# The norm stage of a graph network: score dots with the weights stationary, and the turned stores issued by ScalarE

### Which function is being tuned?

```python
def _layernorm(x, axis=-1, eps=1e-05):
    m = jnp.mean(x, axis=axis, keepdims=True)
    v = jnp.var(x, axis=axis, keepdims=True)
    return (x - m) / jnp.sqrt(v + eps)
...
h = jnp.maximum(_layernorm(x, axis=-1), 0.0)
# in the first layer, with atom = h:
feat_align = jnp.concatenate([atom[src], atom[dst]], axis=-1)
s = feat_align @ W_align.T + b_align       # W_align is 1 x 512
...
gh = atom @ W_hh.T + b_hh                  # reads h turned, features on partitions
```

### What does the change do?

The weights become the stationary operand. `halves` is now a tile of 256 columns for each half of the features, zero but for columns 126 and 127. A window of 128 columns of it, shifted by two for each group, puts the two weights of group q into columns 2q and 2q+1. The moving operand is the turned group, 512 columns. The products of 64 groups are added up in one PSUM bank (two banks for 98 groups), and are copied out once, at the end of the stage, then turned by TensorE and spread into `terms`. TensorE's loop over the groups is written out in full. The stores of the turned h are issued by ScalarE, two groups late, behind the store of h. The loads of the weights wait for the memset of their tile.

```diff
@@ -1188,48 +1188,38 @@
         stats, mv = sp.sb("stats", [P, T, 6]), sp.sb("mv", [P, T, 2])
         rstd = [sp.sb(f"rstd{s}", [P, T]) for s in range(2)]
         shift = [sp.sb(f"shift{s}", [P, T]) for s in range(2)]
-        halves = sp.sb("halves", [P, KC, 2])
+        halves = sp.sb("halves", [P, KC, 2 * P])
+        HELD = P // 2
+        banks = -(-NG // HELD)
+        by_group = [sp.sb(f"by_group{b}", [P, ROWS]) for b in range(banks)]
         ohl = [[sp.sb(f"ohl{l}{s}", [P, 2, P], BF16) for s in range(2)] for l in range(2)]
         ohh = [[sp.sb(f"ohh{l}{s}", [P, 2, AC], BF16) for s in range(2)] for l in range(2)]
         zero_h = sp.sb("zero_h", [P, dm.WIDE], BF16)
         turn = [[sp.ps(f"turn{s}{c}", [P, ROWS]) for c in range(KC)] for s in range(2)]
-        dots = [sp.ps(f"dots{s}", [P, T, 2]) for s in range(2)]
+        dots = [sp.ps(f"dots{b}", [P, ROWS]) for b in range(banks)]
         hist = [sp.ps(f"hist{l}", [P, 512]) for l in range(2)]
         s_x, s_st, s_hTst = sp.sems("x", 4), sp.sems("st", 4), sp.sems("hTst", 4)
         s_w, s_stats, s_mv, s_var, s_rstd, s_shift, s_h, s_turn, s_turned, s_prod, s_term, s_zero, s_oh, s_hist, s_count = (
             sp.sem(n) for n in ("w", "stats", "mv", "var", "rstd", "shift", "h", "turn", "turned", "prod", "term", "zero",
                                 "oh", "hist", "count"))
+        s_clear, s_held_out, s_spread = (sp.sem(n) for n in ("clear", "held_out", "spread"))
         end = At((NG - 1) // 4, (NG - 1) % 4, 4)
         with nc.Block() as block:
             @block.sync
             def _(sync):
                 with nc.allow_non_contiguous_dma(reason="score weights by feature"):
+                    sync.wait_ge(s_clear, 1)
                     for j in range(2):
-                        sync.dma_start(halves[:, :, j], w_align[0, j * D:(j + 1) * D].rearrange("(c p) -> p c", p=P)).then_inc(s_w, 16)
-
-                def store_hT(at):
-
-                    wait_alone(sync, s_turned, KC * at.g + KC, s_held)
-                    turned_dma(sync, hT_out, hT[at.slot(4)], at.g, s_hTst[at.slot(4)], store=True)
+                        sync.dma_start(halves[:, :, P - 2 + j], w_align[0, j * D:(j + 1) * D].rearrange("(c p) -> p c", p=P)).then_inc(s_w, 16)
 
                 def load(at):
                     if not at.below(4):
                         wait_alone(sync, s_h, at.g - 3, s_held)
                     rows_dma(sync, x, x4[at.slot(4)], at.g, dm, at.last(NG), s_x[at.slot(4)])
-                    if not at.below(3):
-                        store_hT(at.shift(-3))
                 over_all(sync, NG, load, lead=8)
-                for d in (-2, -1, 0):
-                    store_hT(end.shift(d))
-                for s in range(4):
-                    sync.wait_ge(s_hTst[s], 16 * uses_of(NG, s, 4))
 
             @block.vector
             def _(dve):
-                def terms_of(at):
-                    dve.wait_ge(s_prod, at.g + 1)
-                    dve.tensor_copy(terms[:, bass.ds(T * at.g, T), :], dots[at.slot(2)][:, :, :]).then_inc(s_term, 1)
-
                 def one_hots(at):
                     if not at.below(2):
                         dve.wait_ge(s_hist, 4 * (at.g - 1))
@@ -1240,6 +1230,7 @@
                             dve.tensor_scalar(ohh[l][at.slot(2)][:, j, :], C.iota[:, 0:AC], edges.hi[:, bass.ds(2 * at.g + j, 1)],
                                               None, ALU.is_equal).then_inc(s_oh, 1)
 
+                dve.memset(halves[:, :, :], 0.0).then_inc(s_clear, 1)
                 dve.memset(zero_h[:, :], 0.0).then_inc(s_zero, 1)
 
                 def step(at):
@@ -1256,17 +1247,22 @@
                     dve.tensor_scalar(rstd[s][:, :], mv[:, :, 1], LN_EPS, None, ALU.add).then_inc(s_var, 1)
                     dve.tensor_scalar(shift[s][:, :], mv[:, :, 0], -1.0, None, ALU.mult).then_inc(s_var, 1)
                     one_hots(at)
-                    if not at.below(3):
-                        terms_of(at.shift(-3))
                     wait_alone(dve, s_var, 2 * g + 2, s_held)
                 over_all(dve, NG, step, lead=8)
-                for d in (-2, -1, 0):
-                    terms_of(end.shift(d))
+                dve.wait_ge(s_prod, NG)
+                for b in range(banks):
+                    dve.tensor_copy(by_group[b][:, :], dots[b][:, :]).then_inc(s_held_out, 1)
+                for b in range(banks):
+                    dve.wait_ge(s_spread, b + 1)
+                    n = min(HELD, NG - HELD * b)
+                    for k in range(T):
+                        dve.tensor_copy(terms[:, :, :].rearrange("p (g k) j -> p g k j", k=T)[:, HELD * b:HELD * b + n, k, :],
+                                        turn[b][0][:, k * P:k * P + 2 * n].rearrange("p (g j) -> p g j", j=2)).then_inc(s_term, 1)
                 dve.wait_ge(s_hist, 4 * NG)
                 for l, edges in enumerate(lists):
                     dve.tensor_copy(edges.count[:, :], hist[l][:, 0:AC]).then_inc(s_count, 1)
                 dve.wait_ge(s_count, 2)
-                dve.wait_ge(s_term, NG)
+                dve.wait_ge(s_term, T * banks)
 
             @block.gpsimd
             def _(pool):
@@ -1287,12 +1283,10 @@
 
                 def products(at):
                     pe.wait_ge(s_turned, KC * at.g + KC)
-                    if not at.below(2):
-                        pe.wait_ge(s_term, at.g - 1)
-                    for k in range(T):
-                        for c in range(KC):
-                            ins = pe.matmul(dots[at.slot(2)][:, k, :], hT[at.slot(4)][:, c, k * P:(k + 1) * P], halves[:, c, :],
-                                            start=c == 0, stop=c == KC - 1)
+                    b, q = at.g // HELD, at.g % HELD
+                    for c in range(KC):
+                        ins = pe.matmul(dots[b][:, :], halves[:, c, P - 2 - 2 * q:2 * P - 2 - 2 * q], hT[at.slot(4)][:, c, :],
+                                        start=q == 0 and c == 0, stop=True, skip_group_check=True)
                     ins.then_inc(s_prod, 1)
 
                 def count(at):
@@ -1311,8 +1305,15 @@
                     count(at)
                     if not at.below(1):
                         products(at.shift(-1))
-                over_all(pe, NG, step)
+                for g in range(NG):
+                    step(At(g // 4, g % 4, 4))
                 products(end)
+                pe.wait_ge(s_turned, KC * NG)
+                for b in range(banks):
+                    pe.wait_ge(s_held_out, b + 1)
+                    for k in range(T):
+                        ins = pe.transpose(turn[b][0][:, k * P:(k + 1) * P], by_group[b][:, k * P:(k + 1) * P], C.ident[:, :])
+                    ins.then_inc(s_spread, 1)
 
             @block.scalar
             def _(act):
@@ -1324,6 +1325,11 @@
                     for c in range(KC):
                         act.wait_ge(s_turn, KC * at.g + c + 1)
                         act.copy(hT[at.slot(4)][:, c, :], turn[at.slot(2)][c][:, :]).then_inc(s_turned, 1)
+
+                def store_hT(at):
+
+                    act.wait_ge(s_turned, KC * at.g + KC)
+                    turned_dma(act, hT_out, hT[at.slot(4)], at.g, s_hTst[at.slot(4)], store=True)
 
                 def step(at):
                     g, s = at.g, at.slot(2)
@@ -1339,8 +1345,14 @@
                         turned(at.shift(-1))
                     act.wait_ge(s_h, g + 1)
                     rows_dma(act, h_out, h4[at.slot(4)], g, dm, at.last(NG), s_st[at.slot(4)], store=True)
+                    if not at.below(2):
+                        store_hT(at.shift(-2))
                 over_all(act, NG, step, lead=8)
                 turned(end)
+                store_hT(end.shift(-1))
+                store_hT(end)
+                for s in range(4):
+                    act.wait_ge(s_hTst[s], 16 * uses_of(NG, s, 4))
                 for s in range(4):
                     act.wait_ge(s_st[s], 32 * uses_of(NG, s, 4))
```

### Where does the old version spend its time?

How to read it: one execution, slowest core, us unless ns; L and a number is a source line. 1 busy time by engine, 2 the same in 40 slices (tenths; PEclk the granted TensorE clock), 3 DMA queues, 4 the chain that set the end, 5 groups by cost and what they waited for, 6 DMA issues and landing times. The chain is left out here.

```text
span 5688.9 us, 98735 instructions
## 1 busy us (share of the span) xinstructions
PE 5181.5 (91%) x26836; PEld 4129.2 (73%) x26836; DVE 4208.4 (74%) x11839; ACT 2854.6 (50%) x4672; POOL 2148.8 (38%) x2211
## 2 busy tenths in 40 slices
PE   7998888779989999999999997969979988899899
PEld 6887777658768888888888886834449977455677
DVE  7887998768867777777777774458879943566566
ACT  5664444334445555555555553435548844455333
POOL 2222333245334444444444435734420066444000
PEclk8777999889999999999999998989989999899999
DMA  7994000046544444444444436979979988899799
GB/s 260 338 344 144 2 3 2 27 145 213 193 141 134 144 137 140 144 137 144 135 142 142 139 117 212 315 247 343 328 254 341 339 278 285 290 306 298 309 417 389
DMA packets 446586, 1196.96 MB, mean 210 GB/s; under 512 B 75814, under 2 KB 131516, under 8 KB 446426
## 3 DMA queue, kind: packets, MB, share of 16 engines
q1 hardware_dynamic: 256096, 648.12, 34.1%
q10 hardware_dynamic: 98554, 358.80, 16.0%
q0 software_dynamic: 91776, 188.25, 10.8%
HBM read 674.21 MB, written 566.42 MB: 218 GB/s over the span
## 5 line engine op out<-in xcount | busy, mean ns | idle before, releaser
L1959 POOL DMA_INDIRECT gi_a<-raw,all_dst_last x392 | 411.9, 1051 | 450.0 <-DVE gi_sum L2070 380.3
L1551 POOL DMA_INDIRECT gru_c<-context,all_src_last x392 | 471.8, 1204 | 116.9 <-issue 105.8
L1679 ACT ACTIVATE gru_new<-gru_pre,gru_bias 128x512 f32<-128x512 f32 x196 | 142.0, 724 | 740.1 <-DVE gru_pre L1749 740.1
L2149 ACT ACTIVATE go_aT<-go_yt,all_coef 128x512 f32<-128x512 f32 x392 | 296.6, 804 | 270.1 <-DMA go_yt<-yT 246.6
L1560 POOL TENSOR_TENSOR gru_rstd<-gru_rstd,all_minus_half 128x4 f32<-128x4 f32 x98 | 102.3, 1044 | 871.2 <-DVE gru_shift L1785 871.2
L647 DVE TENSOR_SCALAR sg_same<-sg_keyrow,sg_ids 128x128 f32<-128x128 f32 x784 | 211.6, 343 | 276.3 <-PE sg_keyrow L600 270.9
L615 PE MATMUL sg_total<-sg_msg,sg_same 128*128 128x256 f32 x1568 | 368.4, 389 | 51.6 <-DMA sg_msg<-z,all_dst_otherT 19.0
L2185 PE MATMUL go_prod<-all_w2b,go_aT 128*128 128x256 f32 x1568 | 364.2, 387 | 34.0 <-ACT go_aT L2149 29.9
L664 ACT COPY sg_out<-sg_total 128x512 f32<-128x512 f32 x392 | 229.4, 585 | 305.2 <-PE sg_total L615 305.2
L615 PEld LDWEIGHTS sg_total<-sg_msg,sg_same 128*128 128x128 f32 x1568 | 293.8, 192 | 104.6 <-issue 51.1
L2185 PEld LDWEIGHTS go_prod<-all_w2b,go_aT 128*128 128x128 f32 x1568 | 292.5, 191 | 106.2 <-ACT go_aT L2149 57.4
(11 more groups left out here) (389 smaller groups left out, 15515.7 us busy)
## 6 DMA issues: line engine op xcount, KB each, us to landing
raw<-sg_out SPq DMA_DIRECT2D x98, 1024.0 KB
yT<-gi_y ACTq DMA_DIRECT2D x196, 512.0 KB
go_yt<-yT SPq DMA_DIRECT2D x196, 512.0 KB
hT<-nrm_hT SPq DMA_DIRECT2D x98, 512.0 KB
gru_hT<-hT SPq DMA_DIRECT2D x98, 512.0 KB
nrm_x<-in_x SPq DMA_DIRECT2D x97, 512.0 KB
h<-nrm_h ACTq DMA_DIRECT2D x97, 512.0 KB
gru_x<-in_x SPq DMA_DIRECT2D x97, 512.0 KB
```

Of the source, the lines that this page charges most:

```text
L1551: pool.indirect_dma_start(c4[g % 4][:, k, :], None, ctx_dram, bass.IndirectOffsetOnAxis(ap=edges.last[:, n:n + 1], axis=0)).then_inc(s_c[g ...
L1959: pool.indirect_dma_start(a4[at.slot(4)][:, 2 * j:2 * j + 2, :].rearrange("p k c -> p (k c)"), None, raw, bass.IndirectOffsetOnAxis(ap=edg ...
L2149: act.activation(aT[s][:, c, :], yt[at.slot(4)][:, c, :], ACT.Relu, bias=coef[:, 1, c:c + 1], scale=coef[:, 0, c:c + 1]).then_inc(s_aT, 1)
```

### How fast was the old version?

| what | value |
|---|---|
| time, median of 3 runs | 5690.46 us |
| time of the profiled execution | 5690.57 us |
| its span | 5688.9 us |
| TensorE busy, mean granted clock | 5181.5 us (91%), 0.949 |
| norm stage, first statistics to last count copy | 33.7 to 493.9 us |
| VectorE, ScalarE busy in 45 to 505 us | 365.58 and 292.79 us |
| moved by DMA from 100 to 480 us | 129.69 MB, mean 341 GB/s |

### What happened to the run time?

Run time went down by 1.2%.

The changed kernel takes 5617.18 us, the median of 4 runs (5615.59 to 5642.67), against 5690.26 us for the kernel before. The ratio is 0.9881, 95% interval 0.9857 to 0.9905: about 1.2% faster, and outside the predicted range of 5655 to 5705 us. The profiled execution took 5615.59 us, its span is 5613.8 us.

A forecast was written before the change was run, and what follows sets the result against it. The prediction took TensorE at clock 0.75 and the DMA engines at share 0.94 to bound the norm stage, afterwards DMA alone. Terms: -15 us (DMA share) + 5 us (stage end) = -10 us, giving 5680 us, range 5655 to 5705 us.

The forecast's parts named there:

- the change in the clock as the deciding question: Norm stage: TensorE's granted clock, averaging 0.75, decides the outcome; expected near 1 after the change.
- DMA alone holds the stage: Norm stage: TensorE stops limiting and only the DMA engines do, at share 0.97 to 0.98 instead of 0.94.
- The term of 15 us: Norm stage: gain from the higher DMA share, 3 to 4% of 440 us, about 15 us.
- VectorE has slack.: Norm stage, 4.6 us a group: VectorE, like ScalarE, was taken to be not near its limit; no size given.
- Loads no longer queue behind the turned stores, which is part of that.: Norm stage loads: freed from waiting behind turned stores, counted inside the gain of about 15 us, without its own size.
- The clock near 1: TensorE in the norm stage: clock expected near 1, since later stages with 256- or 512-column matmuls hold it above 0.9.
- More work, not less: TensorE per norm-stage group at high clock: 4.3 us instead of 3.7, dots 2.37 us, still below 4.6 us.
- The end of the stage, estimated at 5 us: After the norm stage's last dots: two 512-column copies, eight transposes, eight small copies; estimated 5 us, all exposed.
- The 1 us that the sort was to give back: Sort's first matmuls, before at a low clock: 1 us gained, against a later weight load costing under 1 us.
- The other side, 5780 us: Norm stage: clock stays, 5.5 us a group on average, stage grows 90 us; slower by over 0.2% got 0.20.

### Why was the prediction wrong?

The forecast was 5680 us: 10 us gained, with the change in the clock as the deciding question. The measured time is 5617 us.

- **The main cause of the result** is that two holds on the norm stage were removed together. One is TensorE at the lower clock level. The other is the load of x going out a group too late. With only the late load left in place (new dots, turned stores on SyncE three groups late) the kernel took 5673.60 us, at a clock of 0.99 and 348 GB/s. With only TensorE's hold left in place (old dots, turned stores on ScalarE) it took 5674.72 us, with TensorE busy 97% at a clock of 0.75. Each removal alone is worth 0.37%, both 1.2% (5617.18 us, 403 GB/s).
- **The step that failed: "DMA alone holds the stage", worth about 15 us.** The prediction put two resources near their limit: TensorE at a granted clock of 0.75, and the DMA engines at a busy share of 0.94 and 339 GB/s. The first was right. For the second it read the busy share as closeness to a bound, with only 3 to 4% left. The DMA engines then moved 403 GB/s at a share of 1.02. Share and rate are not proportional: 0.95 for 341 GB/s and 1.02 for 403 is 9% less engine time per byte. The term of 15 us measured about 69 us of stage, net of the longer end.
- **"VectorE has slack."** It had, at 4.6 us a group, but it was the next hold. The changed kernel runs at 3.9 us a group, with VectorE's instructions back to back: between 100 and 400 us its statistics waited 1.0 us for x (18.5 us before) and its one-hot tiles 1.4 us for TensorE. The pace could be read from the kernel before, whose statistics start 3.92 us apart (221.93 and 225.85) in a stretch at the upper clock. As an estimate, (4.6 - 3.9) x 98 groups is 69 us, where the prediction had 15.
- **"Loads no longer queue behind the turned stores, which is part of that."** The direction was right and the size was missed by far. Which queue carries the stores has no effect of its own: with the stores on SyncE, but one place later in its order, the kernel took 5617.46 us. With the stores on ScalarE, but each load made to wait until the group that had its buffer was turned and copied, it took 5675.92 us. It is the time of the load's issue that counts. Late loads make a loop: from the load to the end of h it was 12.4 us (240.91 to 253.35 in that variant's timeline). Then came one period P until the next group's h was done, and about 1.2 us for the rest of this group's copies and the issue of the load four groups on. So 4 P = 12.4 + P + 1.2 and P = 4.5 us, as measured (1.573 MB a group at 347 GB/s). The 12.4 us are taken as measured, with the load's own time in them. Early loads go out as soon as h is done. The prediction worked out nothing of this loop, though the trace of before has SyncE's wait for the turned copies (us in total, times, longest, from 100 to 400 us):

```profile
SPq L695 <- ACT nrm_hT L1326: 206.0, 65, 4.9
```

- **The clock near 1.** The forecast clock was right: 1.00 through the whole stage. Its reason, the columns that the matmuls move, is supported in part: with the dots cut to two columns in the changed kernel the clock was 0.88. The written-out loop has no part in it (5692.60 us and clock 0.75 with that alone).
- **"More work, not less" for TensorE, with 2.37 us of dots and 4.3 us in all a group.** Too high by a quarter for the dots. Durations of 592 ns were added up, but the records overlap: the four take 1.88 us from the first start to the last end, one every 0.43 us. The turn, the histograms and the dots overlap too. From the first start to the last end a group takes 3.47 us (246.08 to 249.55), where it took 3.41 us (303.21 to 306.62) before: hardly more work.
- **The end of the stage, estimated at 5 us.** It cost 2.8 us more than before. The 1 us that the sort was to give back did not show: its first 24 us have a mean clock of 0.50, where it was 0.57.
- **The other side, 5780 us** if the clock stayed: did not occur.

The Trainium skill's page "DMA: Bandwidth & Descriptors", section "Where 436 GB/s comes from", states that for transfers between HBM and SBUF the HBM side binds at about 358 GB/s per core, half of the 716 GB/s of a stack. This case's trace disagrees, for a kernel on one core: with loads from HBM and stores to it the window from 100 to 400 us shows 403 GB/s, and single stretches of 10 us 418; here the measurement decides. By that figure 341 GB/s would have looked like a bound nearly reached, which it was not. The Trainium skill's same page, "DMA: Bandwidth & Descriptors", section "Issuing engines are not separate DMA queues", says that transfers started by different engines end up on the same 16 DMA engines, and that spreading them saves only the time to issue them. The two runs on the queue agree: 5617.46 us from SyncE and 5617.18 us from ScalarE, once the loads go out at the same time.

Open: why the DMA engines show a busy share of 0.92 to 0.97 at 336 to 348 GB/s in every run in which something else held the stage, TensorE or the late loads. By the shares and packet counts of the queues a packet takes 158 to 163 ns on average in those runs and 147 ns at 403 to 404 GB/s, whichever engine issues the turned stores; what the longer time consists of no run shows. That VectorE sets the period of 3.9 us now is read from its waits; no run with less work on VectorE was made, so how close behind the DMA engines (share 1.02) stand is open. TensorE doesn't set it: with the narrow dots it was busy 64% and the rate stayed at 405 GB/s.

### What carries over to other kernels?

A DMA busy share near 1 is no proof of a DMA bound. Look for the ring of waits that decides when a load is issued: if an issuing queue holds loads and stores in one order, each load inherits the wait of the store before it, and here four buffers worked like three. For each engine, take the time of one group in a stretch where it waits for nothing: the largest is the next limit (here VectorE's 3.9 us, visible before the change). Where two holds end within a few per cent of one another, taking one away shows little, so judge a pair of changes as a pair. And add up matmuls by the distance of their starts, not by their durations.

### What did the hardware show that had not been expected?

- The busy share of the DMA engines went from 0.95 to 1.02 while the rate went from 341 to 403 GB/s.
- TensorE's clock fell to its lower level again and again (mean 0.75) while the engine was busy 95 to 97% of the time, with two-column matmuls as half of its time. It did not fall in the same stage with 512 columns and 89% busy, and it fell in part (mean 0.88) with a quarter as many two-column records and 64% busy.
- The 512-column fp32 records of 592 ns start 0.43 us apart: four of them span 1.88 us.
